# A graph layer on one core: the exponentials issued ahead of the second chunk step's copy, and seven chunks of the node stage done inside the edge stage

### What does this kernel compute?

```python
# x (6250, 512); src, dst (100000,) with dst sorted; dist (100000, 8)
f = layernorm(x)
h = leaky_relu(f @ W.T + b).reshape(N, 8, 64)
e = leaky_relu((h * w_src).sum(-1)[src] + (h * w_dst).sum(-1)[dst])
a = softmax over the edges of one dst(e) * dist
x = x + segment_sum(h[src] * a[:, :, None], dst, N).reshape(N, 512)
g = layernorm(x)                 # nibbles and flags are read from g
y_add, y_sub = three_layer_net(features(g), Wa, ba), three_layer_net(features(g), Ws, bs)
out = x + g, plus 2.0 at one-hot digits and a carry taken from y_add or y_sub
```

### Which lines change?

There are two edits. In the edge stage ScalarE no longer waits for both steps of a group at the end of that group's turn: the copy of the second one is moved into the next turn, behind that turn's exponentials and the copy of the older sums, and ahead of the copy of the transposed membership. TensorE issues its steps where it did. And seven chunks instead of six are done whole in the edge stage. The seventh, chunk 6, becomes complete at group 87, so its 13 steps fall on groups 103 to 109 and its last VectorE work on groups 110 and 111; its output is stored by a step one group earlier than before. In the node stage the loop then begins at chunk 7 instead of 6. The eighth chunk's front was done ahead already, so one further front, that of chunk 8, now runs in the rounds before the loop's own first chunk, where the VectorE order puts `affine` of chunk 8 ahead of `scale` of chunk 9.

```diff
-WHOLE = 6
+WHOLE = 7
...
-                    for c, _ in at_step(u, FRONT + 17, (0,)):
+                    for c, _ in at_step(u, FRONT + 16, (0,)):
                         if c < WHOLE:
                             store_rows(c)
...
-                def unit_steps(u):
-                    for half in range(2):
-                        for c, i in at_step(u, FRONT + 7, range(UNITS)):
-                            n = 2 * i + half
-                            if c < WHOLE and n < UNITS:
-                                keep_step(c, n)
+                def unit_steps(u, half):
+                    for c, i in at_step(u, FRONT + 7, range(UNITS)):
+                        n = 2 * i + half
+                        if c < WHOLE and n < UNITS:
+                            keep_step(c, n)
...
                 for u in rounds(5, 2):
                     stage(u, exps)
                     stage(u - 2, evacuate)
+                    unit_steps(u - 1, 1)
                     stage(u + 3, turn_member)
                     front(u)
-                    unit_steps(u)
+                    unit_steps(u, 0)
```

### What does the profiler show before the change?

How to read it: one execution, slowest core, us unless ns; L and a number is a source line. 1 busy time by engine, 2 the same in 40 slices (tenths; PEclk the granted TensorE clock), 3 DMA queues, 4 the chain that set the end, 5 groups by cost and what they waited for, 6 DMA issues and landing times. The chain is left out here.

```text
span 1565.3 us, 20453 instructions
## 1 busy us (share of the span) xinstructions
PE 1248.7 (80%) x5787; PEld 832.9 (53%) x5787; DVE 1077.6 (69%) x2716; ACT 474.6 (30%) x1023; POOL 919.4 (59%) x958
## 2 busy tenths in 40 slices
PE   8999836767878678867879778978888898988595
PEld 3344324556656556556656555655655555566132
DVE  4789835656657566657766966777786969796563
ACT  6677511111111111111222132222323232321583
POOL 4667766666666666666665665665666666560430
PEclk9999956888878988888799988989989998999598
DMA  7976566676667777677667777686877686873613
GB/s 244 300 229 221 194 178 181 193 208 196 194 202 207 196 203 211 198 242 208 198 187 250 206 244 219 196 264 193 247 223 237 186 272 190 267 197 113 218 68 115
DMA packets 148985, 324.65 MB, mean 207 GB/s; under 512 B 44719, under 2 KB 45103, under 8 KB 148865
## 3 DMA queue, kind: packets, MB, share of 16 engines
q0 software_dynamic: 63280, 209.02, 47.2%
q1 hardware_dynamic: 85585, 114.26, 22.1%
HBM read 268.35 MB, written 54.61 MB: 206 GB/s over the span
## 5 line engine op out<-in xcount | busy, mean ns | idle before, releaser
L1185 PE MATMUL bank<-gathered,member 128*121 128x260 f32 x3136 | 867.6, 424 | 192.6 <-DVE gathered L1076 95.0
L189 POOL DMA_INDIRECT gathered<-table_h,k_src x784 | 752.3, 960 | 457.6 <-issue 215.8
L1185 PEld LDWEIGHTS bank<-gathered,member 128*121 128x121 f32 x3136 | 601.2, 202 | 376.8 <-issue 167.1
L1076 DVE TENSOR_TENSOR gathered<-gathered,bank 128x512 f32<-128x512 f32 x784 | 478.7, 681 | 4.6 <-DVE bank L1069 0.8
L1039 DVE TENSOR_REDUCE at_dst<-bank 128x56 f32<-128x168 f32 x112 | 37.0, 330 | 297.4 <-remote 271.5
L1270 ACT ACTIVATE memberT<-bank 121x896 bf16<-121x896 bf16 x112 | 102.7, 917 | 382.4 <-remote 269.7
L573 PE MATMUL bank<-k_x_ahead,xT 128*128 128x512 f32 x392 | 171.8, 599 | 7.1 <-DMA xT<-in_xT 6.1
L346 POOL TENSOR_TENSOR k_agg_ahead<-hrow,w_both 128x512 f32<-128x512 f32 x97 | 125.2, 1313 | 67.2 <-DVE hrow L372 67.2
L573 PEld LDWEIGHTS bank<-k_x_ahead,xT 128*128 128x128 f32 x392 | 74.4, 191 | 104.5 <-issue 91.7
L1032 DVE TENSOR_TENSOR member<-bank,k_rel 128x847 f32<-128x847 f32 x112 | 115.4, 1032 | 0.0
L1274 ACT ACTIVATE gathered<-w_diff 128x56 f32<-128x56 f32 x112 | 27.6, 246 | 273.3 <-issue 184.5
(11 more groups left out here) (216 smaller groups left out, 977.2 us busy)
## 6 DMA issues: line engine op xcount, KB each, us to landing
table_agg<-summed SPq DMA_DIRECT2D x111, 243.8 KB
table_h<-hrow SPq DMA_DIRECT2D x49, 260.0 KB, 2.6
xt<-in_x SPq DMA_DIRECT2D x49, 256.0 KB, 4.2
xT<-in_xT SPq DMA_DIRECT2D x49, 256.0 KB, 4.3
gathered<-table_h,k_src POOLq DMA_INDIRECT x784
k_x_ahead<-in_x SPq DMA_DIRECT2D x11, 1024.0 KB
k_agg_ahead<-table_agg SPq DMA_DIRECT2D x10, 1040.0 KB
out<-k_x_ahead SPq DMA_DIRECT2D x6, 1024.0 KB
```

What stands on the lines that cost most here:

```text
L189: pool.indirect_dma_start(out=keep["gathered"][:, g % SLOTS, j, :], out_offset=None, in_=t["h"][:, :], in_offset=bass.IndirectOffsetOnAxis ...
L1076: nc.vector.tensor_tensor(values, values, by_half(coef[:, j * HEADS:(j + 1) * HEADS]).unsqueeze(3) .to_broadcast([P, 2, HEADS // 2, HD]), ...
L1185: last = nc.tensor.matmul(sums_of(g)[:, a, :], member[:, g % M, j, :], gathered[:, g % S, j, a * HALF:(a + 1) * HALF], start=start, stop=stop)
```

### How long did it take before?

| what | value |
|---|---|
| median of three | 1564.82 us |
| profiled execution, its time and its span | 1567.24 us, 1565.3 us |
| TensorE matmul busy over the span | 1248.7 us (80%) |
| VectorE busy | 1077.6 us (69%) |
| GpSimd busy | 919.4 us (59%) |
| ScalarE busy | 474.6 us (30%) |
| stretch 360 to 480 us: TensorE, VectorE busy | 91.60, 73.75 us of 120 |
| last group's sums copied out | 1444.42 us |
| first matmul of the node stage | 1457.35 us |

### Did it help?

The edit hardly moved the run time (+0.36%).

The changed kernel took 1571.62 us, the median of 41 executions (1560.79 to 1583.75), beside 1565.13 us for the kernel before (41 executions, 1559.6 to 1574.57). The ratio is 1.0036, 95% interval 1.0021 to 1.005: slower by some 5.6 us by the ratio, and 6.5 us between the medians. The forecast was 1556 us, with a range of 1543 to 1569 us.

What follows compares the result with a forecast made beforehand. Neither VectorE nor TensorE alone was taken as the limit in the edge stage, and the gather has its own pace; TensorE is nearly full in the last groups. 1564.8 - 8 + 9 - 10 = 1556 us, range 1543 to 1569.

Steps and rivals of the forecast that it cites:

- Step one: ScalarE's order in the edge stage: exponentials no longer wait behind the second copy; of VectorE's 39.6 us wait most returns, -8 us.
- Step two: Edge stage, groups 103 to 109: the seventh chunk's net costs TensorE some 10 us, with VectorE's digits and the store +9 us.
- Step three: Node stage: it loses the seventh chunk, saving less than its whole 14 us because two layers filled waiting time; -10 us.
- The 4.63 us by which scaling chunk 9 held up chunk 8's affine step: Node stage, VectorE: this delay of chunk 8's affine step, and so of y, goes; 4.63 us of the -10 us.
- The 2.82 us of chunk 7's first layer: Node stage, TensorE: chunk 7's first layer behind the wait for chunk 8's front goes; 2.82 us of the -10 us.
- The 3 us of chunk 6's third layer: Node stage, TensorE: chunk 6's third layer goes, 1.04 us and its like, 3 us in all, of the -10 us.
- a little less if a colder clock takes some back: Node stage: a colder TensorE clock may make the -10 us saving a little smaller; no size given.

### Why was the prediction wrong?

**The main cause.** The change moves the net of one chunk of nodes out of the node stage, which gives back 1.0 us for it, into the last groups of the edge stage, where TensorE has hardly any idle time (5.4 of 56.9 us before), and those become 10.6 us longer. With seven chunks alone, in the old ScalarE order, the kernel took 1.008 of the time before (1.005 to 1.0109). The new ScalarE order alone took 0.994 (0.9922 to 0.9958) and pays back a good part of that. Both together took 1.0036 (1.0021 to 1.005).

**Step one, the exponentials ahead of the second copy, forecast at -8 us: right in size.** Alone the new order measured -9.4 us by the ratio and -6.2 us between the medians (1559.39 and 1565.63 us). The forecast took the 39.6 us that VectorE waited ahead of its messages as a ceiling and said that most would come back. In the trace, between 640 and 1385 us, 39.2 us of that wait went and 30.1 us came back as a wait for TensorE's looked-up values a few instructions on. The other 9.1 us came back too, as other waits: VectorE was busy for no more of that stretch than before (550.4 beside 554.7 us). So the gain is measured, and the path by which it comes is not shown.

**Step two, the seventh chunk inside the edge stage, forecast at +9 us: right in kind, some 2 us low.** Groups 103 to 111 took 67.5 us instead of 56.9, and in the 29.2 us from 1416.5 us TensorE was busy all the time. The forecast put the chunk's work on TensorE at some 10 us, of which about half would hide at first; over these groups TensorE's busy time rose by 13.2 us, and 2.7 us of that found idle time. With the chunk's three layers in that stage on 128 of their 512 columns the same groups took 59.0 us. So some 8.5 of the 10.6 us are plain matmul time. Behind the last group the write-back of the shared rows came 0.6 us later (3.97 us from the last copy of sums to VectorE's addition, 3.34 before). All three traces with six chunks whole have 3.3 to 3.4 us there, and all four with seven have 3.9 to 4.0, also the one with the matmuls cut. So it isn't matmul time; the chunk's 1 MB store beside it is a likely reason that no run isolated.

**Step three, the node stage giving back 10 us: wrong; it gave 1.0 us.** This is the step that turned a gain into a loss: 9 of the 14.6 us between the forecast change (-9 us) and the measured one (+5.6 us). The forecast had seen that chunk 6's first two layers ran in time that TensorE would otherwise wait. It then added three savings that it took to be on the path, and they weren't there to add:

- *The 4.63 us by which scaling chunk 9 held up chunk 8's affine step.* The affine step prepares the normalisation, ScalarE then makes y by it, and VectorE makes the features from y. The affine step did move: ScalarE began chunk 8's y 14.8 us behind the stage's first matmul (1481.63 less 1466.84) instead of 20.4 (1477.73 less 1457.35). But the next step in VectorE's program that TensorE waits for is the one that makes chunk 8's features, and the scaling now stood ahead of that one. The timeline of VectorE in the changed kernel:

```profile
1481.43 0.17 DVE L1836 TENSOR_SCALAR k_more<-k_frstd 128x4 f32<-128x4 f32 x1
...
1482.10 4.64 DVE L1812 TENSOR_TENSOR gathered<-gathered,rsum_after 128x512 f32<-128x512 f32 x4
1486.66 1.23 DVE L1385 CAST k_feats<-k_y 128x24 bf16<-128x24 f32 x1
1487.81 1.68 DVE L1387 SCALAR_TENSOR_TENSOR hits_after<-k_y,k_countdown 128x64 f32<-128x64 f32 x4
...
1490.34 0.42 DVE L1411 SCALAR_TENSOR_TENSOR k_feats<-best_after,first_after 128x12 bf16<-128x12 f32 x4
```

  And in the kernel before:

```profile
1479.36 0.18 DVE L1385 CAST k_feats<-k_y 128x24 bf16<-128x24 f32 x1 [1.66 <-ACT k_y L1663]
1479.44 0.62 DVE L1387 SCALAR_TENSOR_TENSOR hits_after<-k_y,k_countdown 128x64 f32<-128x64 f32 x4
...
1480.93 0.42 DVE L1411 SCALAR_TENSOR_TENSOR k_feats<-best_after,first_after 128x12 bf16<-128x12 f32 x4
```

  In the changed kernel y was done by 1483.23 us (begun at 1481.63, 1.60 us long), and the features began only behind the scaling, at 1486.66. The last four instructions for the features began at 1490.34 us, 23.5 us behind the first matmul. Before, they began at 1480.93 us, 23.6 us behind it. The new order did fill a wait of 1.66 us, and the features began 2.2 us earlier (19.8 instead of 22.0 us behind the first matmul). But now they ran beside GpSimd's adds, and their first two lines took 2.9 us instead of 0.8 (1.23 and 1.68 us, before 0.18 and 0.62). That took the gain back.
- *The 2.82 us of chunk 7's first layer.* It did go from behind the wait. But TensorE's program has chunk 8's transposes ahead of chunk 7's second layer. What that layer reads was there at 1485.64 us (ScalarE's five copies of chunk 7's first layer, from 1483.13 us, 2.51 us long), and TensorE stood idle until chunk 8's features came and its transposes began, at 1490.86. The second layer began 24.5 us behind the first matmul, before 26.0. Of the saving 1.5 us is left.
- *The 3 us of chunk 6's third layer.* It went. But in front of chunk 8's first layer TensorE now waited 1.86 us, where before it had none, and then its clock fell:

```profile
1496.00:1500.00 4.00, 4.00 (x22) 1.18 (x20) 3.87 (x5) 0.06 (x1) 4.00 (x4) 0.97 0.07 27
1504.00:1508.00 4.00, 4.00 (x9) 1.61 (x9) 3.90 (x12) 4.00 (x9) 0.34 (x2) 0.50 0.02 5
```

  This is the time per engine, as above; the granted clock is 0.97 in the first stretch and 0.50, the lower of its two levels (1.2 and 2.4 GHz), in the second. The first eight matmuls of chunk 8's second layer took 5.85 us there instead of 3.70. So it was not the long idle time of 20.41 us that made them slow: the clock had come back while chunk 7's second layer ran, which took 6.10 us for its first eight matmuls in both kernels. The 1.86 us came through the fronts once more. VectorE scaled chunk 10, ScalarE's y of chunk 9 waited for that, and the copies that TensorE needed stood behind it:

```profile
1494.04 4.64 DVE L1812 TENSOR_TENSOR k_agg_ahead<-k_agg_ahead,rsum_after 128x512 f32<-128x512 f32 x4
...
1499.94 1.59 ACT L1663 ACTIVATE k_y<-k_x_ahead,k_offset,k_frstd 128x112 f32<-128x112 f32 x4 [4.87 <-DVE k_more L1836]
1501.44 2.96 ACT L1696 ACTIVATE h_odd_after<-bank,k_b 128x512 f32<-128x512 f32 x5
```

  By the second layer of chunk 9 the changed kernel was 1.4 us behind the kernel before (51.1 and 49.7 us from the first matmul). It came out 1.0 us ahead only later; in the kernel before the first eight matmuls of chunk 10's second layer took 5.15 us, in the changed kernel 3.70. The forecast's clause on this, "a little less if a colder clock takes some back", was right in kind and too small.

The Trainium skill, "TensorE: Matmul & The Clock Gate", section "HAM oscillation — how this bites in real kernels", describes this: a matmul burst that follows too long a wait starts at the lower clock again. The trace agrees: behind 20.41 us without a matmul chunk 7's second layer began at a granted clock of 0.50. It also shows such a fall behind a wait of only 1.86 us, with 5.85 us for matmuls that took 3.70.

Two cuts show that the beginning of the stage isn't paced by TensorE's work. In the kernel before, with chunk 6's second layer in the node stage on 128 of 512 columns, TensorE's idle time ahead of chunk 7's first layer grew from 8.63 to 14.47 us, the stage went from 107.95 to 109.4 us, and the ratio was 1.0019 (0.9992 to 1.0046). In the changed kernel, with VectorE's scaling of chunks 9 and 10 on an eighth of the values, the stage went from 107.0 to 104.6 us and the ratio from 1.0036 to 1.001 (0.9995 to 1.0024). It is paced by the fronts of the chunks that follow (load, scale, add, statistics, features), and a chunk taken out of it takes out the filling of the wait.

Not all of the loss is located. The pieces add up to -9.4 + 10.6 + 0.6 - 1.0 = +0.8 us beside a measured +5.6 us; with the medians, -6.2 for the order, they give +4.0 beside +6.5. Seven chunks alone took 12.5 us more by the ratio and 10.8 us by the medians, while the traces show 10.0 us in the last groups, 0.6 us in the write-back and -1.2 us in the node stage, 9.4 us in all. The two halves alone multiply to 1.002, which is 2.6 us under the measured 1.0036. That is within their intervals, and whether the halves disturb each other stays open. Putting chunk 8's features ahead of chunk 9's scaling, or chunk 7's second layer ahead of chunk 8's transposes, wasn't tried.

### What carries over to other kernels?

Before work is moved out of a stage, find what the stage waits for without it: work that fills a wait is free where it stands, and costs its full time in a stretch where its engine is always busy. When one step of an in-order engine is moved ahead of a long instruction, ask which step that instruction now stands in front of. Two edits that come together should be priced apart: here one was worth 6 to 9 us, and the other hid it. And a wait that is gone from one line of a trace is not yet a gain: look whether the engine is busy for more of the stretch.

### What did the runs show of the hardware?

VectorE and GpSimd slow each other down. In the node stage of the kernel before, VectorE's scaling took 2.50 us for four tiles with GpSimd idle, and 4.63 us with GpSimd's adds beside it:

```profile
1462.83 2.50 DVE L1812 TENSOR_TENSOR k_agg_ahead<-k_agg_ahead,rsum_after 128x512 f32<-128x512 f32 x4
...
1471.84 4.63 DVE L1812 TENSOR_TENSOR gathered<-gathered,rsum_after 128x512 f32<-128x512 f32 x4
1472.68 6.14 POOL L1632 TENSOR_TENSOR gathered<-gathered 128x512 f32<-128x512 f32 x4 [1.03 <-DVE gathered L1812]
```

GpSimd's four adds took 6.14 us there and 4.95 us beside short VectorE work. In the changed kernel a 24-element cast that takes 0.18 us in the kernel before took 1.23 us when the features fell beside the adds, and the four instructions behind it 1.68 us instead of 0.62. That is why the features of chunk 8 were no earlier than before. The Trainium skill, "SBUF — State Buffer", section "SBUF: two separate sides", puts it down to a port pair that the two engines hold in turn, each for a whole instruction. The trace agrees in that both engines' instructions get longer when they overlap; the cast's 1.23 us, about the length of one of GpSimd's adds (1.24 us, a quarter of 4.95), looks more like turns than like a shared bandwidth, but no run here was made to tell them apart.

The matmuls' cut also had a price. With 5.4 us less of TensorE work in the node stage of the kernel before, the stage was 1.5 us longer in the trace. The clock didn't fall where the work was missing: the first eight matmuls of chunk 7's second layer took 5.15 us, before 6.10. It fell later, to 0.50 from 1494 to 1496 us, where those of chunk 8 took 5.40 us instead of 3.70, though TensorE had waited no longer than 0.19 us at a time since it was at 1.00. Why it fell there stays open.
